# LSTM bias pieces over full rows, output turned inside the steps, and attention norms two batches ahead

### What is the reference?

```python
x = x + _L0_gnn_ref(_layernorm(x), adj, ...)
x = x + _L0_ffn_ref(_layernorm(x), ...)
x = x + _L1_gnn_ref(_layernorm(x), adj, ...)
x = x + _L1_ffn_ref(_layernorm(x), ...)
x = x + _L2_gnn_ref(_layernorm(x), adj, ...)
x = x + _L2_ffn_ref(_layernorm(x), ...)      # the LSTM over 512 steps
x = x + _L3_gnn_ref(_layernorm(x), adj, ...)
x = x + _L3_ffn_ref(_layernorm(x), ...)      # attention, then the last mixture

def _L2_ffn_ref(x, W_ih, W_hh, b_ih, b_hh, W_lin, b_lin, fw_att, bw_att):
    x_proj = einsum('btd,gd->btg', x, W_ih) + b_ih + b_hh
    # per step: i, f, g, o = split(x_proj_t + h @ W_hh.T)
    #           c = sigmoid(f) * c + sigmoid(i) * tanh(g);  h = sigmoid(o) * tanh(c)
    g = argmax(lstm_out @ W_lin.T + b_lin, -1)[..., None]
    w = g * lstm_out
    inc = cumsum(w, axis=1)
    return 2.0 * lstm_out + (inc - w) * fw_att + (inc[:, -1:, :] - inc) * bw_att

def _L3_ffn_ref(x, ln1_w, ln2_w, wq, wk, wv, wo, router_w, w1, w2, w3):
    h = rmsnorm(x, ln1_w)
    # q (4 heads of 32), k and v (2 heads of 32, each used twice), rotary tables on q and k
    att = softmax(causal(q @ k.T / sqrt(32)))
    x = x + (att @ v) @ wo.T
    # then a mixture of 8 experts, top 2, over rmsnorm(x, ln2_w), added to x
```

### What does the change do?

Bias pieces: `b_sum` and `ones` grow from one row to 128 rows, of which `b_sum` holds zeros in all but the first. The bias pieces of the first chunk are issued before the input rows are ready. The LSTM's result: for three of the four position tiles a product with the identity inside a step turns one tile of one batch, and VectorE adds it to `X` in the same step (steps 296 to 358 and 424 to 454, every second one); after the last step only the broadcast of the last row and the fourth tile are left. Attention: the first normalization and the RMS factor of batch b + 2 are computed during batch b, in two `h` buffers; the turning and the projections of batch b + 1 are placed earlier and spread over its four units, with the tail of batch b - 1 between them in the shared bank. `X` plus `X1` is added by VectorE in the last mixture and no longer by GpSimd in the attention.

```diff
@@ -844,7 +844,8 @@
                                         xz[:, :, :] if adds_z else X[:, b, :, :], ALU.add)\
                             .then_inc(acc_set.sem, 1)
                     else:
-                        v.tensor_copy(acc[:, :, :], X[:, b, :, :]).then_inc(acc_set.sem, 1)
+                        v.tensor_tensor(acc[:, :, :], X[:, b, :, :], src[:, b, :, :], ALU.add)\
+                            .then_inc(acc_set.sem, 1)
                     for e in range(E):
                         if gated:
                             if e + 1 < E:
@@ -1391,6 +1392,8 @@
 FILLERS = 3
 WIDE = (P, 64, B, P)
 LN_EVERY = 6
+OUT_AT = 296
+LATE_AT = 424
 def lstm(nc, res, X):
@@ -1414,7 +1417,7 @@
               res["front_zF"][0][:, :].rearrange("p (t d) -> p t d", t=T),
               res["front_zF"][1][:, :].rearrange("p (t d) -> p t d", t=T)]
         z = sb("z", [P, D])
-        ones, zeros, b_sum = sb("ones", [1, PIECE * B]), sb("zeros", [P, P]), sb("b_sum", [1, 4 * D])
+        ones, zeros, b_sum = sb("ones", [P, PIECE * B]), sb("zeros", [P, P]), sb("b_sum", [P, 4 * D])
         hz = sb("hz", [P, 2, 2 * P - B])
         sig_if, gc = sb("sig_if", [P, 2, B]), sb("gc", [P, 2, B])
         prods, sig_o, tanh_c = sb("prods", [P, 2, B]), sb("sig_o", [P, B]), sb("tanh_c", [P, B])
@@ -1432,7 +1435,18 @@
         prods_done, c_done, h_done = sem("prods_done"), sem("c_done"), sem("h_done")
         logits_ready, l0_ready, sums = sem("logits_ready"), sem("l0_ready"), sem("sums")
         last_turned, lastT_ready = sem("last_turned"), sem("lastT_ready")
-        out_ready, x_done = sem("out_ready"), sem("x_done")
+        out_ready, x_done, out_turned = sem("out_ready"), sem("x_done"), sem("out_turned")
+
+        def out_unit(t):
+
+
+            n = (t - OUT_AT) // 2
+            if t % 2 or n < 0:
+                return None
+            if n < 2 * B:
+                return n // B, n % B
+            n = (t - LATE_AT) // 2
+            return (2, n) if 0 <= n < B else None
         steps_of = lambda e: seq[:, e * CHUNK + 1:(e + 1) * CHUNK + 1, :]
         by_batch = lambda a: a.rearrange("p t b -> p b t")
@@ -1452,7 +1466,7 @@
                     o = gate(c % 2, which, k * P, (k + 1) * P)
                     cols = slice(which * D, (which + 1) * D)
                     if kind == 0:
-                        pe.matmul(o, b_sum[0:1, cols], ones[0:1, :], start=(k == 0 and which != 1),
+                        pe.matmul(o, b_sum[:, cols], ones[:, :], start=(k == 0 and which != 1),
                                   stop=False, skip_group_check=True)
                     else:
                         t0 = c * CHUNK + k * PIECE + 1
@@ -1489,12 +1503,14 @@
                 for k in range(T):
                     pe.wait_ge(z_ready, k + 1)
                     for i in range(T):
-                        ins = pe.transpose(bank[k][:, i * P:(i + 1) * P], z0[k][:, i, :], res["ident"][:, :])
+                        ins = pe.transpose(bank[2 * k + 1][:, i * P:(i + 1) * P], z0[k][:, i, :], res["ident"][:, :])
                     ins.then_inc(z_turned, 1)
                 pe.wait_ge(started, 1)
-                pe.wait_ge(const_set, 5)
+                pe.wait_ge(const_set, 6)
+                for n in range(0, 16, 2):
+                    piece(0, n)
                 pe.wait_ge(seq_ready, T)
-                for n in range(16):
+                for n in range(1, 16, 2):
                     piece(0, n)
                 for t in range(N):
                     c, s = t // CHUNK, t % CHUNK
@@ -1505,6 +1521,13 @@
                     gate_step(t, par, s, 2).then_inc(g_ready, 1)
                     gate_step(t, par, s, 3).then_inc(o_ready, 1)
                     extra = 0
+                    if out_unit(t) is not None:
+                        i, b = out_unit(t)
+                        pe.wait_ge(sums, SUMS * 8 * (i + 1))
+                        pe.transpose(TR[:, P:2 * P],
+                                     seq[:, i * P + 1:(i + 1) * P + 1, b], res["ident"][:, :])\
+                            .then_inc(out_turned, 1)
+                        extra = 1
                     if t % LN_EVERY == 5 and t // LN_EVERY < UNITS:
                         pe.wait_ge(z_ready, T + t // LN_EVERY + 1)
                         pe.transpose(TR[:, 0:P], z[:, :], res["ident"][:, :]).then_inc(z_turned, 1)
@@ -1529,12 +1552,11 @@
                     if b >= 4:
                         pe.wait_ge(x_done, b - 3)
                     o = bank[b % 4]
-                    pe.matmul(o, res["ident"][0:B, b:b + 1].broadcast_to([B, P]), lastT[:, :].unsqueeze(1).broadcast_to([B, T, D]),
+                    pe.matmul(o, res["ident"][0:B, b:b + 1].broadcast_to([B, P]),
+                              lastT[:, :].unsqueeze(1).broadcast_to([B, T, D]),
                               start=True, stop=False, skip_group_check=True)
-                    for i in range(T):
-                        ins = pe.matmul(o[:, i * P:(i + 1) * P], seq[:, i * P + 1:(i + 1) * P + 1, b],
-                                        res["ident"][:, :], start=False, stop=True, skip_group_check=True)
-                    ins.then_inc(out_ready, 1)
+                    pe.matmul(o[:, (T - 1) * P:], seq[:, (T - 1) * P + 1:N + 1, b], res["ident"][:, :],
+                              start=False, stop=True, skip_group_check=True).then_inc(out_ready, 1)
             @block.scalar
             def _(a):
...
@@ -1648,7 +1670,8 @@
                     apply_of(k)
                 v.memset(hz[:, :, :], 0.0).then_inc(h_done, 1)
                 v.memset(gc[:, 1, :], 0.0).then_inc(c_done, 1)
-                v.tensor_tensor(b_sum[:, :], res["b_ih"][:, :], res["b_hh"][:, :], ALU.add).then_inc(started, 1)
+                v.wait_ge(const_set, 6)
+                v.tensor_tensor(b_sum[0:1, :], res["b_ih"][:, :], res["b_hh"][:, :], ALU.add).then_inc(started, 1)
                 v.memset(inc[:, :, :], 0.0)
                 v.tensor_tensor(diff_half[:, :], res["fw_att"][:, :], res["bw_att"][:, :], ALU.subtract)\
                     .then_inc(started, 1)
...
@@ -1670,6 +1693,12 @@
                         .then_inc(h_done, 1)
                     if t // LN_EVERY < UNITS and t % LN_EVERY in (0, 2, 4):
                         unit(t // LN_EVERY, t % LN_EVERY // 2)
+                    if out_unit(t) is not None:
+                        i, b = out_unit(t)
+                        outs += 1
+                        v.wait_ge(out_turned, outs)
+                        v.scalar_tensor_tensor(out=X[:, b, i, :], in0=TR[:, P:2 * P],
+                                               scalar=2.0, in1=X[:, b, i, :], op0=ALU.mult, op1=ALU.add)
                     if c and s >= 7 and s % 2:
                         sums_of(c - 1, (s - 7) // 2)
                     if c > 1 and s == 1:
...
@@ -1982,17 +2012,20 @@
         o_ready = c("o_ready", per=U, credit=2)
         rtotal_ready, rsums_turned = c("rtotal_ready"), c("rsums_turned")
         rsumsF_ready, y_scaled = c("rsumsF_ready"), c("y_scaled", credit=1)
-        wo_ready, x1_ready, x_done = c("wo_ready"), c("x1_ready"), c("x_done")
+        wo_ready, x1_ready = c("wo_ready"), c("x1_ready")
         def run(eng, front, main):
-            front(0, 0)
-            main(0, 0, (1, 1), None)
-            with eng.Fori(0, B // 2 - 1) as j:
-                main(j * 2 + 1, 1, (j * 2 + 2, 0), (j * 2, 0))
-                main(j * 2 + 2, 0, (j * 2 + 3, 1), (j * 2 + 1, 1))
-            main(B - 1, 1, None, (B - 2, 0))
-            main(None, None, None, (B - 1, 1))
+
+            front()
+            main(0, 0, (1, 1), (2, 0), None)
+            with eng.Fori(0, B // 2 - 2) as j:
+                main(j * 2 + 1, 1, (j * 2 + 2, 0), (j * 2 + 3, 1), (j * 2, 0))
+                main(j * 2 + 2, 0, (j * 2 + 3, 1), (j * 2 + 4, 0), (j * 2 + 1, 1))
+            main(B - 3, 1, (B - 2, 0), (B - 1, 1), (B - 4, 0))
+            main(B - 2, 0, (B - 1, 1), None, (B - 3, 1))
+            main(B - 1, 1, None, None, (B - 2, 0))
+            main(None, None, None, None, (B - 1, 1))
         with nc.Block() as block:
             @block.tensor
...
@@ -2067,39 +2100,44 @@
                                             res["woT"][:, :], start=True, stop=True)
                         ins.then_inc(wo_ready.sem, 1)
-                def front(b, q):
-                    turn_h(b, q)
+                def front():
+                    turn_h(0, 0)
                     for k in range(5):
-                        project(b, q, k)
-                    scores(b, q, 0)
-
-                def main(b, q, nxt, prev):
+                        project(0, 0, k)
+                    scores(0, 0, 0)
+
+                def main(b, q, nxt, after, prev):
                     for u in range(U):
+                        if nxt and u == 0:
+                            pe.wait_ge(v_copied.sem, v_copied.done(b))
+                            turn_h(*nxt)
                         if prev and u == 1:
```

(156 more changed lines are left out.)

### Where does the old version spend its time?

One profiled execution on the slowest core, in us unless ns is written; L12 is line 12 of the kernel. 1 busy time (PEld: TensorE's weight loads), 2 busy tenths in 40 slices (PEclk: granted clock), 3 DMA queues, 4 the chain that ended last, 5 costly groups with the idle time before them and its releaser, 6 DMA issues. The chain is left out here.

```text
span 5038.0 us, 84140 instructions
## 1 busy us (share of the span) xinstructions
PE 4649.9 (92%) x28955; PEld 3756.8 (75%) x28955; DVE 2480.6 (49%) x9070; ACT 2023.6 (40%) x5839; POOL 327.0 (6%) x523
## 2 busy tenths in 40 slices
PE   8899988889899989999999989999877769999999
PEld 5688865566677779999999966777544448888888
DVE  3355558677555543333333324444455545555555
ACT  1244434444333324444444414555455543333332
POOL 1000000111000000000000000000022210000000
PEclk9999999899999989999999959999888889999999
DMA  4000000000000000000000000000000000000000
GB/s 144 0 0 0 0 1 0 1 0 0 1 0 0 0 1 1 1 1 1 1 1 1 1 1 0 0 0 0 1 1 0 0 0 5 4 4 6 4 4 7
DMA packets 31622, 24.66 MB, mean 5 GB/s; under 512 B 4250, under 2 KB 28882, under 8 KB 30932
## 3 DMA queue, kind: packets, MB, share of 16 engines
q1 hardware_dynamic: 30052, 20.94, 1.4%
q10 hardware_dynamic: 1392, 1.38, 0.1%
HBM read 18.12 MB, written 4.19 MB: 4 GB/s over the span
## 5 line engine op out<-in xcount | busy, mean ns | idle before, releaser
L703 PEld LDWEIGHTS psum<-r_L_W,m_hF 128*128 128x128 f32 (+1 forms) x6144 | 762.3, 191 | 110.8 <-issue 46.7
L703 PE MATMUL psum<-r_L_W,m_hF 128*128 128x128 f32 (+1 forms) x6144 | 774.2, 276 | 12.3 <-ACT m_hF L764 12.3
L1469 PE MATMUL psum<-l_hz,r_W_hhT 128*128 128x128 f32 (+2 forms) x4096 | 579.8, 282 | 11.3 <-DVE l_hz L1669 8.8
L1469 PEld LDWEIGHTS psum<-l_hz,r_W_hhT 128*128 128x128 f32 x4096 | 507.9, 195 | 51.7 <-DVE l_hz L1669 22.2
L759 ACT ACTIVATE m_gate<-psum 128x512 f32<-128x512 f32 (+1 forms) x384 | 228.8, 596 | 598.6 <-PE psum L192 597.0
L861 DVE SCALAR_TENSOR_TENSOR m_acc<-psum,m_c,m_acc 128x128 f32<-128x128 f32 x1344 | 378.5, 344 | 177.6 <-PE psum L703 170.7
L808 DVE TENSOR_TENSOR m_hF<-psum,m_gate 128x512 f32<-128x512 f32 (+1 forms) x384 | 263.1, 689 | 390.0 <-ACT m_gate L759 386.2
L192 PE MATMUL psum<-m_z_high,m_W_high 128*128 128x512 f32 (+1 forms) x1024 | 436.9, 427 | 15.1 <-DVE m_W_low L830 15.1
L192 PE MATMUL psum<-m_z_high,m_W_low 128*128 128x512 f32 (+1 forms) x1024 | 404.4, 395 | 0.0
L192 PE MATMUL psum<-m_z_low,m_W_high 128*128 128x512 f32 (+1 forms) x1024 | 404.4, 395 | 0.0
L1477 PE MATMUL psum<-r_W_ihT,l_zeros 128*128 128x128 f32 x2664 | 398.7, 283 | 0.0
(11 more groups left out here) (288 smaller groups left out, 7628.0 us busy)
## 6 DMA issues: line engine op xcount, KB each, us to landing
r_X<-in_x SPq DMA_DIRECT2D x16, 256.0 KB, 4.3
out_x<-r_X SPq DMA_DIRECT2D x16, 256.0 KB, 2.2
r_L_W<-in_L_w1T SPq DMA_DIRECT2D x1, 1364.0 KB
r_L_W<-in_L_w3T SPq DMA_DIRECT2D x1, 1364.0 KB
r_adj_t<-in_adj_t ACTq DMA_DIRECT2D x1, 1024.0 KB, 6.2
r_L_W<-in_L_w2T SPq DMA_DIRECT2D x8, 128.0 KB
r_WihT<-in_WihT SPq DMA_DIRECT2D x1, 1024.0 KB
r_WhhT<-in_WhhT SPq DMA_DIRECT2D x1, 1024.0 KB
```

Of the source, the lines that this page charges most:

```text
L703: ins = pe.matmul(Y[e % 2][:, t * P:(t + 1) * P], hF[e % 2 * C + j][0:size, t * P:(t + 1) * P], w["W2"][0:size, e, j, :], start=(j == 0), ...
L1469: return pe.matmul(gate(par, n, c0, c0 + wide), res["W_hhT"][:, n * D:(n + 1) * D], hz[:, t % 2, h0:h0 + wide], start=False, stop=True, sk ...
```

### What were the times without the change?

| what | value |
|---|---|
| time, median of 3 runs | 5037.71 us (5036.31 to 5039.08) |
| the profiled execution's own time, and its span | 5039.77 us, 5038.0 us |
| TensorE matmul busy | 4649.9 us, 92% |
| VectorE, ScalarE, GpSimd busy | 2480.6 us (49%), 2023.6 us (40%), 327.0 us (6%) |
| granted TensorE clock, mean | 0.957 of full speed |
| granted TensorE clock, 2820 to 2920 us (LSTM steps) | 1.00 |
| granted TensorE clock, 2940 to 3020 us (last steps and end of the LSTM) | 0.50 |
| granted TensorE clock, 3620 to 4100 us (attention) | 0.72 to 0.87 |
| TensorE matmul busy in stretches of 40 us, 3620 to 4100 us | 25.80 to 30.58 us |

### What was predicted before the run?

In each of three changed stages TensorE or a wait of TensorE was taken to set the pace. Terms of -36 + 2 - 19 - 60 + 2 = -111 us, plus a little at the LSTM's start, led to 4924 us, range 4870 to 4980.

### What happened to the run time?

| what | before | after |
|---|---|---|
| time, median of 4 runs | 5038.4 us (5036.31 to 5039.23) | 4905.3 us (4902.26 to 4907.63) |
| span of the profiled execution | 5038.0 us | 4905.7 us |
| granted TensorE clock, mean | 0.957 | 0.972 |

A forecast was written before the change was run, and what follows sets the result against it.

The forecast's parts named there:

- the attention: Attention, 16 batches: norms two batches ahead remove TensorE's wait for normalized rows and part of the slow clock, 60 us in all.
- 4.5 + 2.2 us of waits: Attention, per batch: TensorE's waits for the normalized rows (72.1 us in 16 batches) and the first rotation (34.5 us).
- about 1 us of slow clock: Attention, per batch: slow clock behind the wait, where one product takes 1108 ns and its twin 628; about 1 us.
- waits that come back at the single bank: Attention: all projections keep one bank, so waits for its readers partly return; 3.8 us a batch counted as gain.
- the bias piece of the LSTM: LSTM steps: the one-row matmul drains TensorE, making it late by 0.17 us; 248 bias steps give 42 us, say 36.
- The LSTM's start: Start of the LSTM: a little gained, with no number given.
- The end of the LSTM: After the last LSTM step: six of eight turning records go in each of 16 batches, 1.2 us each, 19 us.
- The in-step turns: LSTM steps: turns replace fillers and VectorE adds their results while TensorE computes gates; about +2 us in all.
- a wider addition: Last mixture: its wider addition costs perhaps 2 us.

### Why was the prediction right, and which of its terms were not?

It forecast 4924 us with a range of 4870 to 4980 and measured was 4905.3 us. Direction and range held, but the sum hides errors of both signs: the gains were counted too small by some 40 us together, and a loss of 20 us was not foreseen.

The main cause of the outcome is the attention, 83 us of the 133. TensorE had waited for the normalized rows of the next batch, up to 4.3 us at a time, and then worked at a lower clock (0.82 over the attention). With only the norms taken two batches ahead, and the rest of the attention in its old order, the kernel took 4948 us and the attention 450.9 us instead of 493.6; the new order of turning, projections and tail around the shared PSUM bank gave the other 40 us, to 410.6 us. TensorE's waits fell from 136.5 to 110.0 to 87.7 us in these three kernels (sums over the list of waits of the attention without its first batch), so 49 of the 83 us are waits. The rest is TensorE's busy time, which fell from 354.4 to 338.0 to 319.8 us for the same 2900 records while the granted clock over the attention rose from 0.82 to 0.89 to 0.95. The prediction had counted 60 us, 3.8 us a batch, and measured was 83.0 / 16 = 5.2. It set 4.5 + 2.2 us of waits and about 1 us of slow clock in each batch against waits that come back at the single bank, about half of the whole. In the waits this came out: it leaves some 2.8 us a batch, and they fell by 48.8 / 16 = 3.05; of what came back the largest is 30.3 us in all before the third projection, until the tail's addition frees the bank. The mis-sized term is the clock: 1 us a batch was read from one slow projection, and the busy time of the whole stage fell by 34.6 / 16 = 2.2 us.

The second cause is the bias piece of the LSTM, 39 of the 42 us that its steps gained. The prediction read it from two neighbouring steps, 2.17 us with the one-row product and 2.00 us without, as TensorE arriving late for the next gates, took 42 us and then rounded down to 36. That reading was right: with the one-row product put back alone the kernel took 4950.7 us and its steps 38.6 us more, between the 36 and the 42. The other 3.6 us may be the turns that stand in place of fillers. That TensorE's lateness was all but some 2 us of the effect is shown by the kernel that kept the one-row product but dropped one filler (a product with zeros) beside it: the steps took 1036.3 us, against 1034.0 with full rows, 1072.6 with the one-row product and all fillers, and 1076.2 before, and the time was 4914.3 us. So the recurrent chain, 2.01 us a step, sets the pace once TensorE is on time. The Trainium skill, page "TensorEngine Tiling (Array Packing)", section "Key Properties", says that a change of tiling mode drains TensorE. The trace agrees as far as it goes: in the steps the next product started 0.41 us after the one-row product and 0.22 us after a full one; which mode a one-row product runs in, no row tells.

The LSTM's start was called "a little" and gave 7.6 us. There the first chunk's sixteen pieces alternate between one row and 128. Timeline of the kernel before, then of the changed one:

```profile
1863.18 0.80 PE L1459 MATMUL psum<-l_seq,r_W_ihT 128*128 128x128 f32 x2
...
1863.90 0.79 PE L1455 MATMUL psum<-l_ones,l_b_sum 1*128 1x128 f32 x2
...
1864.62 0.80 PE L1459 MATMUL psum<-l_seq,r_W_ihT 128*128 128x128 f32 x2
```

```profile
1861.75 3.43 PE L1469 MATMUL psum<-l_ones,l_b_sum 128*128 128x128 f32 x16
...
1865.01 1.95 PE L1473 MATMUL psum<-l_seq,r_W_ihT 128*128 128x128 f32 x16
...
1866.80 1.06 PE L1483 MATMUL psum<-l_hz,r_W_hhT 128*128 128x128 f32 x8
```

Alternating, each product took 0.72 us, the full one too; eight full-row products in a row took 3.43 us, the other eight 1.95 us, and all sixteen, from the first product to the first gates, 5.05 us instead of 11.4. With one-row pieces put back, but in the new order (the eight bias products first, then the eight others), the same view shows:

```profile
1862.83 3.78 PE L1469 MATMUL psum<-l_ones,l_b_sum 1*128 1x128 f32 x16
1866.54 3.78 PE L1473 MATMUL psum<-l_seq,r_W_ihT 128*128 128x128 f32 x16
1870.12 1.51 PE L1483 MATMUL psum<-l_hz,r_W_hhT 128*128 128x128 f32 x8
```

That is 7.3 us from the first product to the first gates, and 7.3 us again in the kernel with one filler fewer. So the new order gave 4.1 of the 6.4 us gained here and the full rows 2.2 us, the latter with a clock that came back earlier (the 5.05 us are 4.8 and 6.0 us in two other kernels with full rows, so the 2.2 us are known to about 1 us). And eight one-row products in a row took as long as eight full-row ones (3.78 us both, at half clock): what costs is the change from the one kind to the other, in either direction.

The end of the LSTM was forecast at 19 us and gave 20.9 us: six of the eight turning records per batch went, at about 0.2 us each. The in-step turns were charged 2 us and cost nothing.

The term that was missing is the last mixture: forecast +2 us for a wider addition, measured +22.5 us, and the addition has no visible part in it. VectorE stood idle about 3.3 us at the top of its loop at six of its turns, with nothing to wait for, and TensorE some 2.4 us behind it; the rest of the loss goes with a granted clock of 0.99 instead of 1.00 in these turns. Sixty tiny instructions placed ahead of that loop, which compute nothing that is used, removed the idle time and took the mixture from 867.4 to 844.7 us and the kernel from 4905.3 to 4885.1 us; the instruction queue moved 0.61 MB instead of 0.84 (0.58 before the change), and within the mixture 5 packets instead of 36 (5 before the change). So the changed code ahead had moved the loop to a place where its turns must load instructions again. The Trainium skill, page "Runtime: NRT & Kernel Launch", section "Instruction fetch mechanics", says that an engine other than TensorE holds two blocks of 256 instructions, and that a taken branch to a target outside them stalls for a load. By that rule, as an estimate from the page's 256, VectorE's loop here, of which the trace has 350 records in each turn, can lie over two blocks or over three, depending on its start alone. The trace agrees: the stall and the 31 added packets in the mixture came and went with the position, and one of them started at 4099.6 us, inside an idle time of VectorE that ran from 4098.3 to 4101.7. At which position the block borders lie on the chip no run showed.

### What carries over to other kernels?

Compare neighbouring steps of a loop that should be alike: a difference of 0.17 us between a step with a one-row product and one without was 39 us of the kernel. A one-row product between full-row ones delays its neighbours, so put such products in a row, or pad them to full rows with zeros, where TensorE is nearly late. A wait that is removed pays again where TensorE's clock falls behind it, here 49 us of waits and 35 us of busy time; read the second share from TensorE's busy time over the whole stage, since single products went both ways (1108 to 628 ns, and 628 to 834). After any change to the code, look at every loop behind it: an idle time with no releaser on the first line of a long loop's body, with more traffic on the instruction queue, can be a matter of where the loop lies, and a few dozen idle instructions ahead of it can be worth 20 us.

### What did the runs show of the hardware that was not expected?

- Changing between one-row and full-row products is slow, and the one-row product itself is not: alternating, each took 0.72 us at half clock, while eight of either kind in a row took 3.78 us, 0.47 us each (3.43 us in the changed kernel, where the clock was rising).
- In the changed kernel, with the pieces over full rows and in the new order, the granted clock came back earlier; with one-row pieces in the new order it was still 0.50 from 1860 to 1870 us. Busy time and clock in stretches of 10 us, kernel before and changed kernel:

```profile
1850.00:1860.00 10.00, 3.25 (x12) 2.14 (x12) 8.51 (x47) 1.19 (x2) 5.80 (x13) 0.50 0.01 2
1860.00:1870.00 10.00, 8.72 (x26) 6.02 (x26) 2.16 (x11) 1.19 (x2) 0.00 (x0) 0.50 0.00 0
```

```profile
1850.00:1860.00 10.00, 3.21 (x12) 2.15 (x12) 8.45 (x47) 1.20 (x2) 6.30 (x14) 0.55 0.00 2
1860.00:1870.00 10.00, 9.47 (x64) 8.75 (x64) 3.07 (x16) 2.46 (x10) 0.00 (x0) 0.77 0.01 2
```

- At one place in the program the same loop of VectorE stands idle 3.3 us at the top of a turn, at another 0.5 us at most, with no other engine to wait for; over the last mixture that is 22.7 us (867.4 against 844.7).
